# Cross-attention kernel: passes of ones on TensorE before x lands, and a new order of the first sweeps and loads

### Which function is being tuned?

```python
def reference(x, ctx, W_qs, W_ks, W_vs, fc_w, fc_b, ln_g, ln_b):
    # x (2, 512, 256); ctx (2, 1024, 256); N_HEAD 16, K_DIM = V_DIM 64
    qh = (x @ W_qs).reshape(B, Lq, 16, 64)
    kh = (ctx @ W_ks).reshape(B, Lk, 16, 64)
    vh = (ctx @ W_vs).reshape(B, Lk, 16, 64)
    attn = softmax(einsum('bqhd,bkhd->bhqk', qh, kh) / 8, axis=-1)
    out = einsum('bhqk,bkhd->bqhd', attn, vh).reshape(B, Lq, 1024)
    h = out @ fc_w + fc_b + x
    return layernorm(h) * ln_g + ln_b        # eps 1e-5
```

### What does the change do?

Thirty matmuls of a 128 x 128 tile of ones stand ahead of the first turn, into the `heads` bank. k's first half of phase 0 is projected right behind q, ahead of the two turns of ctx's second half; sweeps 0 and 1 stand ahead of k's second half; each later pair of sweeps moves one place forward against the v projections, so the last two v projections stand behind the last sweep. The orders of ScalarE and VectorE and the PSUM banks follow. On the load queue the second weights of q and k are asked for ahead of the bias row and of the first output weights.

```diff
+WARMING = 30
@@ uses_in_order
-    order += [(("q", 0), (1,)), (("turn", 0, 4), (2,)), (("turn", 0, 5), (0,))]
-    order += [(("k", 0, 0), HEADS), (("k", 0, 1), (2,))]
-    order += [(("v", 0, j), (j % 2,)) for j in range(QT)]
-    order += [(("q", 1), (2,)), (("max", 0), (0,)), (("k", 1, 0), HEADS)]
+    order += [(("q", 0), (1,)), (("k", 0, 0), HEADS), (("turn", 0, 4), (2,)), (("turn", 0, 5), (0,))]
+    order += [(("k", 0, 1), (1,))]
+    order += [(("v", 0, j), ((2 * j) % 3,)) for j in range(QT)]
+    order += [(("q", 1), (2,)), (("max", 0), (1,)), (("k", 1, 0), HEADS)]
@@ sync engine
             load_wv(0)
+            eng.wait_ge(wqk_split, 1)
+            load_wqk(1)
             row(fcb_row, fc_b).then_inc(fcb_in, 16)
             load_wo(0)
-            for n in range(1, 3):
-                eng.wait_ge(wqk_split, n)
-                load_wqk(n)
+            eng.wait_ge(wqk_split, 2)
+            load_wqk(2)
@@ tensor engine
+            eng.wait_ge(ones_set, 2)
+            for _ in range(WARMING):
+                nc.tensor.matmul(heads[:, 0:P], ones_r[:, :], ones_r[:, :], start=True, stop=True)
             eng.wait_ge(consts, 1)
             for g in range(QT):
                 turn(0, g)
             project_q(0)
+            project_k(0, 0)
             turn(0, 4)
             turn(0, 5)
-            project_k(0, 0)
+            sweep(0)
+            sweep(1)
             project_k(0, 1)
-            for j in range(QT):
-                sweep(2 * j)
-                sweep(2 * j + 1)
+            for j in range(QT - 1):
+                sweep(2 * j + 2)
+                sweep(2 * j + 3)
                 project_v(0, j)
+            project_v(0, QT - 1)
             project_q(1)
             max_rows(0)
             project_k(1, 0)
@@ scalar engine
             q_hi(0)
+            k_hi(0, 0)
             turn_hi(0, 4)
             turn_hi(0, 5)
-            k_hi(0, 0)
             k_hi(0, 1)
@@ vector engine
-            for g in range(TURNS):
+            for g in range(QT):
                 turn_lo(0, g)
             q_lo(0)
             k_lo(0, 0)
-            pieces(0)
-            pieces(1)
+            turn_lo(0, 4)
+            turn_lo(0, 5)
+            for s in range(QT):
+                pieces(s)
             k_lo(0, 1)
-            for s in range(2, FIRST):
+            for s in range(QT, FIRST):
                 pieces(s)
```

### Where does the old version spend its time?

How to read it: one execution, slowest core, us unless ns; L and a number is a source line. 1 busy time by engine, 2 the same in 40 slices (tenths; PEclk the granted TensorE clock), 3 DMA queues, 4 the chain that set the end, 5 groups by cost and what they waited for, 6 DMA issues and landing times.

```text
span 470.2 us, 6794 instructions
## 1 busy us (share of the span) xinstructions
PE 440.7 (94%) x2534; PEld 264.0 (56%) x2534; DVE 300.7 (64%) x360; ACT 313.3 (67%) x389; POOL 373.2 (79%) x252
## 2 busy tenths in 40 slices
PE   5999999999999999999999999999999999899682
PEld 4674555555465666556565656555565656344341
DVE  2766566666576665657476665767776668744857
ACT  3346776776768677777778677776778677665320
POOL 4509766989889879898889879898889869877855
PEclk9999999999999999999999999999999999979986
DMA  7530203002030201202030201202030101000011
GB/s 223 179 91 1 70 2 91 2 13 68 0 103 1 79 1 40 65 7 75 1 103 0 82 0 39 65 11 70 0 103 1 59 0 35 25 11 1 19 48 45
DMA packets 19371, 21.51 MB, mean 46 GB/s; under 512 B 3340, under 2 KB 16524, under 8 KB 19340
## 3 DMA queue, kind: packets, MB, share of 16 engines
q1 hardware_dynamic: 19052, 20.04, 13.9%
q10 hardware_dynamic: 288, 1.05, 0.8%
HBM read 19.79 MB, written 1.29 MB: 45 GB/s over the span
## 4 chain that ended last, share of the span: by engine, by line
PE 60%; POOL 18%; DVE 7%; ACT 7%; issue 6%; DMA 1%; POOLq 0%; SPq 0%; ACTq 0%; DVEq 0%
PE heads L598 16%; PE st L583 13%; POOL ksum L382 12%; PE pair L546 8%; PE single L502 6%; PE single L526 4%; PE pair L526 4%; PE pair L502 2%; POOL o_norm L388 2%; PE pair L629 2%; PE single L607 2%; ACT st L772 2%; DVE piece L872 2%; ACT probs L762 2%; DVE y L940 1%
## 5 line engine op out<-in xcount | busy, mean ns | idle before, releaser
L382 POOL TENSOR_TENSOR ksum<-ksum,probs 128x1024 f32<-128x1024 f32 x90 | 214.5, 2384 | 50.6 <-ACT probs L762 43.9
L872 DVE TENSOR_REDUCE piece<-pair 128x2 f32<-128x1024 f32 x120 | 147.1, 1225 | 97.1 <-PE pair L546 97.1
L762 ACT ACTIVATE probs<-st 128x1024 f32<-128x1024 f32 x128 | 124.5, 1023 | 80.4 <-PE st L583 76.7
L772 ACT ACTIVATE st<-seed 128x1024 f32<-128x1024 f32 x118 | 118.8, 1030 | 0.6 <-DMA seed<-maxima 0.6
L598 PE MATMUL heads<-probs,v 128*64 128x512 f32 x512 | 118.9, 605 | 0.1
L598 PEld LDWEIGHTS heads<-probs,v 128*64 128x64 f32 x512 | 34.1, 138 | 63.5 <-issue 57.1
L546 PE MATMUL pair<-k_hi,q_hi 64*128 64x512 f32 x240 | 60.0, 496 | 4.7 <-DVE piece L872 1.9
L546 PEld LDWEIGHTS pair<-k_hi,q_hi 64*128 64x128 f32 x240 | 22.6, 184 | 59.9 <-DVE piece L872 27.0
L911 DVE RECIPROCAL den<-den 128x128 f32<-128x128 f32 x60 | 52.5, 918 | 4.4 <-ACT den L747 4.3
L583 PE MATMUL st<-q_hi,k_hi 64*128 64x512 f32 x256 | 51.8, 400 | 1.7 <-ACT st L772 1.5
L583 PE MATMUL st<-q_hi,k_lo 64*128 64x512 f32 x256 | 51.3, 396 | 0.0
(11 more groups left out here) (147 smaller groups left out, 664.2 us busy)
## 6 DMA issues: line engine op xcount, KB each, us to landing
seed<-maxima SPq DMA_DIRECT2D x15, 512.0 KB, 3.9
wqk_raw<-in_L_xattn_W_qs SPq DMA_DIRECT2D x16, 128.0 KB, 3.6
wqk_raw<-in_L_xattn_W_ks SPq DMA_DIRECT2D x16, 128.0 KB, 4.0
wv_raw<-in_L_xattn_W_vs SPq DMA_DIRECT2D x8, 256.0 KB, 4.6
wo_raw<-in_L_xattn_fc_w SPq DMA_DIRECT2D x16, 128.0 KB, 2.0
ctx_raw<-in_ctx SPq DMA_DIRECT2D x3, 512.0 KB, 6.6
y<-in_x ACTq DMA_DIRECT2D x1, 512.0 KB, 3.8
ctx_raw<-in_ctx ACTq DMA_DIRECT2D x1, 512.0 KB, 6.0
```

What stands on the lines that cost most here:

```text
L382: eng.tensor_tensor(ksum[n % 2][:, :, :], left[:, :, :], probs[c % 4][:, :, :], ALU.add).then_inc(ksum_done, 1)
L762: nc.scalar.activation(probs[c % 4][:, :, :], st[c % 2][:, :].rearrange("p (h q) -> p h q", h=2), ACT.Exp).then_inc(exp_done, 1)
L772: nc.scalar.activation(st[c % 2][:, :].rearrange("p (h q) -> p h q", h=2), seed[n % 2][:, :, :], ACT.Copy).then_inc(seeded, 1)
L872: nc.vector.tensor_reduce(piece[n % 2][:, half, :, qt], sweep_banks(s)[:, :].rearrange("p (h k) -> p h k", h=2), AX.X, ALU.max, negate=Tru ...
```

### How fast was the old version?

| | |
|---|---|
| three runs | 472.11, 468.49, 472.10 us (median 472.1) |
| the profiled execution: time / span | 472.27 / 470.2 us |
| TensorE matmul busy | 440.7 us, 94% |
| GpSimd busy | 373.2 us, 79% |
| ScalarE busy | 313.3 us, 67% |
| VectorE busy | 300.7 us, 64% |
| chain that ended last, share of the span | TensorE 60%, GpSimd 18%, VectorE 7%, ScalarE 7%, issue 6%, DMA 1% |

### Faster or slower?

Slower: a run takes 0.55% more time than it did.

The changed kernel is slower by about half a per cent: 472.21 us median of 20 executions (471.87 to 474.37) against 470.06 of 20 of the kernel before (468.39 to 472.11); ratio 1.0055, 95% interval 1.0043 to 1.0066. The three times of before that stood ahead of the prediction had two of the slowest of these twenty among them.

A forecast was written before the change was run, and what follows sets the result against it. It took TensorE, busy 94% of the span, to bound the body, so only an earlier start of the first scores counts: maxima at 27.4 instead of 28.6, 1.2 us net, carried to the end; predicted 470.9 us, range 467.3 to 472.8.

The forecast's parts named there:

- The thirty passes fill the wait for x.: Start of TensorE: thirty passes of ones fit into the wait for x and bring the full rate forward; no duration given.
- TensorE runs at half its rate before about 13 us; the passes bring the full rate forward, q ends near 10.9 instead of 12.4, a gain of 1.5 us.: First q projection: six passes take 2.93 us, against 1.38 at 13.99; an earlier full rate gains 1.5 us.
- The starting time of the forecast: Time of the kernel before from which the forecast counted its gain: 472.1 us, from three executions.
- VectorE starts reducing near 15.0; two v projections behind the last sweep put the maxima near 27.4.: Row maxima of the first scores: reductions start near 15.0 instead of 17.54, sweep 7 waits until about 22.7, maxima near 27.4.
- the yardstick, 28.6: Start of the transposed row maxima in the kernel before, 28.62 us, from which the forecast took 27.4.
- Bias row and output weights asked for later take nothing off the W_ks load.: Load queue: both stand behind W_ks, so asking for them later does not move its split at 9.45 us.
- Nothing behind it is altered, so it should be carried to the end.: Rest of the kernel behind the row maxima: the 1.2 us gain lasts to the end, 0.25% of the span.
- the gain of 1.2 us that was forecast: Net gain at the transposed row maxima, 28.6 - 27.4 us.
- The other side: Start: passes fail to hold the rate, q takes 2.9 us, second v costs 1.4 us: 473.5 us; no chance of its own.

The follow-up runs named there:

- seven wide passes: Changed kernel with seven passes of ones of 512 columns instead of thirty of 128; 469.81 us median, ratio 0.9989 (0.9977 to 1.0001) to the kernel before.

### Why was the prediction wrong?

**The measured outcome and its main cause.** The change made the kernel 0.55% slower (472.2 against 470.1 us). The main cause is the thirty passes of ones: they last 6.66 us on TensorE, from 1.31 on, while x is there at 4.7, so the first transposes start at 7.77 and the first q projection at 11.2 instead of 9.4. With the passes alone added to the kernel before, it was slower by 0.33% (interval 0.19 to 0.47%); with fourteen passes instead of thirty in the changed kernel it was level with before (1.0005) and 1.5 us faster than with thirty; with no passes and the new order alone it was level too (1.0006, interval 0.9991 to 1.0022). The two kernels with thirty passes took the same time (472.34 us with the old order, 472.21 with the new; their spans have medians of 470.05 and 470.0). That they read 0.33 and 0.55% comes from the kernel before, whose median was 470.45 in one session and 470.06 in the other.

**"The thirty passes fill the wait for x."** This is the step that failed first. The forecast never multiplied thirty by a duration. A pass took 0.22 us at half rate, so fourteen (3.25 us) would have fitted into the 3.4 us from 1.3 to 4.7, and thirty overran x by three. The forecast left q waiting for the W_ks weights, until 9.45; in the changed kernel they were split at 9.4, and q waited until 11.2 for the transposes behind the passes.

**"TensorE runs at half its rate before about 13 us; the passes bring the full rate forward, q ends near 10.9 instead of 12.4, a gain of 1.5 us."** The premise was read from one execution, and it does not hold for the typical one. Two more traces of the unchanged kernel, with times at its median, had q take 1.68 and 1.66 us instead of 2.93, and the first exponential at 29.4 instead of 31.3 us. There was little for the passes to gain in such executions, and their whole delay remained: first exponential at 31.84, 2.4 us later than there. Of that 1.8 us is q's later start (11.2 instead of 9.36), the rest the new order. By the end 1.7 us of it were left (span 470.0 against 468.3). The first trace of before was of one of its slowest executions (472.27 us, where twenty had a median of 470.06), so the comparison of the first two traces shows only 0.5 us. That the passes bring the full rate forward at all is not shown: with thirty it came at about 10.6 us, with fourteen at 9.3, with seven wide ones at 10.6, and without any ahead of 9.4 twice and at about 12.8 and 13.7 in two other traces. The starting time of the forecast, 472.1 us, came from three executions, two of them the slowest of the twenty, and lay 2.0 us above their median.

The Trainium skill, "TensorE: Matmul & The Clock Gate", Part 1 on the HAM clock gate, says that the hardware's watch on TensorE's activity runs freely and is not restarted by a kernel, so that the number of slow matmuls at the start differs from run to run. The traces of the unchanged kernel agree that the moment differs: the doubling comes ahead of 9.4 us in two and at about 13.7 in one, with the same work in front of it. They do not agree in size: the same section puts the scatter of that moment at 500 ns either way, and here it is over 4 us; the measurement decides.

**"VectorE starts reducing near 15.0; two v projections behind the last sweep put the maxima near 27.4."** The mechanism was right for the condition that was assumed, and the size came out with some luck. With fourteen passes, where q ended at 10.74, the pieces began at 14.96 and the maxima were transposed at 27.38. Inside, the two v projections took 3.1 us and not 2.8, and the last sweep could start at 22.4 and not at 22.7. And six passes at full rate were taken at 1.4 us from the chain, which counts only what lies behind the group before; from their own start they take 1.6 to 1.7, and fourteen passes had q end near 10.8 because it began half a microsecond earlier. What was wrong is the yardstick, 28.6: at the same rate the old order has them at 26.74. So the new order, called a gain in the forecast, costs about 0.6 us up to the first exponential when the rate is equal. It starts the pieces 0.7 us earlier (14.96 against 15.67), but takes 12.4 us from there to the maxima against 11.1, because 24 instead of 12 passes of v stand behind the last sweep. The pair of thirty-pass kernels says the same: 31.84 with the new order, 31.26 with the old. Both differences are between single traces. In the whole this loss is not seen: the timed runs of the order alone (1.0006, interval 0.9991 to 1.0022) neither show nor exclude it, and the two kernels with thirty passes have the same median span.

**"Bias row and output weights asked for later take nothing off the W_ks load."** Right: GpSimd began to split the weights at 7.42 us after the change and at 7.48 before, and over all traces at 6.84 to 7.48 with the old order of loads and 6.97 to 7.43 with the new.

**"Nothing behind it is altered, so it should be carried to the end."** Right for the first 406 us, and not behind them. From the first exponential to the one at 406.6 us (traced kernel before) a kernel's distance from the first trace of before changes by no more than 0.25 us (by 0.1 us for the changed kernel). Behind it TensorE's clock drops for short stretches, at places that differ, and from that exponential to the end the eight traces took between 62.2 and 63.7 us: a scatter larger than the gain of 1.2 us that was forecast. The kernel with seven wide passes had its first exponential 1.0 us later than the typical execution of before and yet the shorter span, 467.9 against 468.3. The windows there (granted clock behind the five busy columns), of a typical execution of before, and then of the changed kernel:

```profile
406.00:409.00 3.00, 0.96 (x4) 0.65 (x6) 2.22 (x2) 2.68 (x4) 3.00 (x2) 0.91 0.00 0
409.00:412.00 3.00, 3.00 (x16) 1.88 (x16) 0.07 (x1) 1.89 (x3) 0.80 (x2) 0.52 0.00 0
...
444.00:446.00 2.00, 2.00 (x11) 2.00 (x11) 0.69 (x1) 0.00 (x0) 1.92 (x2) 0.50 0.00 0
```

```profile
406.00:409.00 3.00, 2.20 (x16) 1.30 (x16) 1.99 (x2) 1.82 (x2) 2.92 (x4) 1.00 0.00 0
409.00:412.00 3.00, 1.49 (x10) 0.72 (x10) 1.69 (x2) 2.58 (x4) 2.67 (x2) 1.00 0.00 0
...
444.00:446.00 2.00, 0.59 (x3) 0.62 (x4) 0.22 (x1) 0.00 (x0) 2.00 (x3) 0.53 0.20 66
```

The changed kernel escapes the first stretch in this execution, and that gives back 0.7 of its 2.4 us. The work ahead of the stretch doesn't tell the two apart: in both TensorE waited 1.32 us, ran one group, and waited 0.99 us more. Behind that wait the same two matmuls took 0.80 us in the typical execution of before and 0.50 in the changed kernel:

```profile
408.53 0.80 PE L583 MATMUL st<-q_hi,k_hi 64*128 64x512 f32 x2 [0.99 <-ACT st L772]
```

```profile
411.01 0.50 PE L585 MATMUL st<-q_hi,k_hi 64*128 64x512 f32 x2 [0.99 <-ACT st L780]
```

The second stretch, at 444, costs both about the same. Both kernels have TensorE idle ahead of it for 3.9 us, until GpSimd has o's low part. The Trainium skill, "TensorE: Matmul & The Clock Gate", under "HAM oscillation — how this bites in real kernels", says that a long wait of the engine lets the clock fall and that the matmuls behind it run slow. The rows of the second stretch agree: behind the 3.9 us the clock reads 0.50, which is 1.2 GHz.

**The other side.** The prediction's way to a slower time (the passes fail to hold the rate, q still takes 2.9 us) did not happen: q took 1.62. The loss came by the length of the passes, for which it had neither a term nor a rival. Its range, 467.3 to 472.8, held the measured 472.2, but by luck: it was laid around a starting time 2.0 us too high. Its direction was wrong.

**Still open.** How often the unchanged kernel starts early was not counted: its 29 spans have a median of 468.5, which is near the two early traces (468.3 and 468.2), and that is the ground for calling them typical; 2 of the 29, and 1 of 15 on another chip, are at 470.1 us or more, as the late trace is (470.2). What sets the moment of the full rate stays open, and so does whether any number of passes moves it. A part of the time lies outside the span: its median is 2.15 us for the changed kernel and 2.02 for the unchanged one, and no run told why.

### What carries over to other kernels?

Before a start-up effect of TensorE's rate is priced from a trace, see where that execution stands among the timed ones, and read a second one: here the same kernel began its scores at 29.4 or at 31.3 us. Work that only fills a wait must be shorter than the wait at the slow rate; price it as count times duration, and leave it out of the way of the first real input. When a group of work is moved ahead, count what then stands behind the last step that feeds the critical result: here one v projection, 1.4 us, outweighed a start of the reductions 0.7 us earlier, as read up to the first exponential.

### What did the runs show of the hardware?

- Busy passes from 1.3 us on did not bring the full rate before about 10.6 us. In both kernels with thirty passes TensorE had matmuls without a break from 1.31 us on and was still at half rate when the third turn ran at 9.49 (1.06 us for four transposes, 0.60 later); with seven wide passes the doubling came at about 10.6, and in executions with no passes at all ahead of 9.4 twice, and at about 12.8 and 13.7. Whether passes move it is not shown.
- Passes of ones, each with its own weight load, at half rate: one of 128 columns took 0.22 us (thirty in 6.66), and seven of 512 columns took 3.35 us in all: four times the columns for about twice the time.
- The granted clock reads 1.00 in windows of the start in which matmuls plainly run at half rate; there only equal matmuls tell (a pair of 512-column passes takes 1.05 against 0.62 us, and the next pair starts 0.86 against 0.46 us behind it).
- The clock does not fall in every execution behind the same waits: after idle stretches of 1.32 and 0.99 us it read 0.52 from 409 to 412 us in an execution of the unchanged kernel, and 1.00 in the traced one of the changed kernel.
- The spans of the unchanged kernel spread over 3.6 us (466.7 to 470.3 in 29), those of the changed one over 1.6 (469.8 to 471.4 in 20). It fits that q waits for the passes, past the doubling seen in both thirty-pass traces, but that is only argued: with fourteen passes, where q does not wait for them, twelve spans spread over 1.7 us too (467.7 to 469.4).
